# Attention's output turned by transposing transfers instead of on TensorE, with four reorderings around it, in an attention and mixture-of-experts kernel

### What is the reference?

```python
h = _layernorm(x)                                   # x: (64, 256, 256) f32
q, k, v = heads(h @ wq + bq), heads(ctx @ wk + bk), heads(ctx @ wv + bv)
attn = softmax(q @ k.T / sqrt(16) + neg(mask)) * group_prob
x = x + merge(attn @ v) @ wo + bo
xt = _layernorm(x).reshape(-1, 256)                 # 16384 tokens
top_w, top_i = top_k(softmax(xt @ gate_w + gate_b), 2)   # 32 experts, capacity 1229
ye = gelu(xe @ w1[e] + b1[e]) @ w2[e] + b2[e]       # per expert, 256 -> 1024 -> 256
x = x + sum of the two experts' rows, weighted
```

### Which lines change?

`att` is no longer transposed on TensorE and split from PSUM. ScalarE and VectorE split it in place into two float16 halves in `att16`, and SyncE's queue turns both with two transposing transfers into `aT`, issued behind the spread of k. The output projection waits for these transfers. The gate's matmuls stand behind the second scores. The residual sum `x1` and its statistics stand earlier on VectorE, the second normalisation `xn2` earlier on ScalarE and its coefficients earlier on GpSimd; `row_lo`, the last input of the other transposing transfers (`x2T`), stands last on VectorE, behind the first unit's normalisation and the slots. The exponential of the gate moves to the next step.

```diff
@@ SyncE, behind the spread of k, ahead of the load of res
+                c = s.back(2)
+                if c.exists():
+                    sp.wait_ge(att_lo_done, c.n + 1)
+                    if after(c.n):
+                        sp.wait_ge(proj_done, c.n)
+                    for t in range(TT):
+                        sp.dma_start_transpose(out=aT[:, t, :, :], in_=att16[:, t, :]).then_inc(aT_turned, 16)
@@ GpSimd: scatter(e, first, count) issues the transfers first..first+count-1
                 group_probs(b, 0)
                 if e.exists():
-                    scatter(e, 1)
-
-                group_probs(b, 1)
+                    scatter(e, K, 1)
                 if c.exists():
                     pool.wait_ge(mv2_done, TT * (c.n + 1))
...
+                group_probs(b, 1)
+                if e.exists():
+                    scatter(e, K + 1, 1)
@@ ScalarE
-                if c.exists():
-                    act.wait_ge(aT_done, c.n + 1)
...
-                    act.activation(aT_hi[...], ps_b[:, :], ACT.Copy).then_inc(aT_hi_done, 1)
+                if e.exists():
+                    act.wait_ge(top_done, e.n + 1)
...
+                        ins = act.activation(wrd[:, e.par, t, 1:2], top[:, t, 0:1], ACT.Exp, bias=top[:, t, 1:2], scale=-1.0)
+                    ins.then_inc(edl_done, 1)
                 probs_copy(b, -2)
...
                 probs_copy(b, 0)
+                if c.exists():
+                    act.wait_ge(nb2_done, c.n + 1)
...
+                        ins = act.activation(xn2[:, t, :], x1[:, c.par, t, :], ACT.Identity, bias=nb2[:, t:t + 1], scale=rs2[:, t:t + 1])
+                    ins.then_inc(xn2_done, 1)
                 if b.exists():
                     exp_unit(b, 2)
...   (q_hi)
+                if o.exists():
+                    act.wait_ge(norm_done, UNITS * (o.n + 1))
+                    if after(o.n):
+                        act.wait_ge(aT_turned, 16 * TT * o.n)
+                    act.activation(att16[:, :, 0:D], att[:, o.par, :, :], ACT.Copy).then_inc(att_hi_done, 1)
                 probs_copy(b, 1)
-                if d.exists():            (the exponential of the gate, to wrd)
...
-                    (xn2)
@@ TensorE
-                    pe.wait_ge(aT_lo_done, c.n + 1)
+                    pe.wait_ge(aT_turned, 16 * TT * (c.n + 1))
...
-                            three(po, aT_hi[:, t, k, :], aT_lo[:, t, k, :], w_hi[:, 3, k, :], w_lo[:, 3, k, :], k == 0, False)
+                            three(po, aT[:, t, k, :], aT[:, t, 2 + k, :], w_hi[:, 3, k, :], w_lo[:, 3, k, :], k == 0, False)
...
+                probs_T(b, -1)
+                if b.exists():
+                    scores(b, 1)
                 if d.exists():            (the gate's matmuls)
                     pe.wait_ge(x2T_turned[d.par], 16 * TT * (d.pair + 1))
...
-                probs_T(b, -1)
-                if b.exists():
-                    scores(b, 1)
...
                 probs_v(b, 0)
-                if o.exists():
-                    pe.wait_ge(norm_done, UNITS * (o.n + 1))
-                    if a.exists():
-                        pe.wait_ge(q_lo_done, a.n + 1)
-                    for t in range(TT):
-                        for k in range(DC):
-                            ins = pe.transpose(ps_b[...], att[:, o.par, t, P * k:P * k + P], ident)
-                    ins.then_inc(aT_done, 1)
@@ VectorE: the new order within a step ("att_lo" is new; the rest is moved)
-  sums(-1), aT_lo, least(0), inverses(-1), v32, stats, normalise(-3), aggregate, sums(0), cT_lo, lg, least(1),
-  inverses(0), k_lo, top, x1, normalise(-2), stats of x1, xnT_lo, least(2), sums(1), aggregate of x1, inverses(1),
-  topi, normalise(-1), picks, sums(2), inverses(2), least(3), q_lo, cs, row_lo, slots, normalise(0), idx
+  sums(-1), least(0), inverses(-1), v32, stats, normalise(-3), aggregate, sums(0), cT_lo, x1, least(1), lg,
+  inverses(0), stats of x1, k_lo, normalise(-2), aggregate of x1, top, xnT_lo, least(2), sums(1), inverses(1),
+  topi, normalise(-1), picks, sums(2), inverses(2), att_lo, least(3), q_lo, cs, normalise(0), slots, idx, row_lo
+                    dve.tensor_tensor(att16[:, :, D:2 * D], att[:, o.par, :, :], att16[:, :, 0:D], ALU.subtract).then_inc(att_lo_done, 1)
```

More of the change, by code:

```diff
@@ L192, in moe_kernel @@
         att = sb("att", [P, 2, TT, D])
-        aT_hi = sb("aT_hi", [P, TT, DC, P], F16)
-        aT_lo = sb("aT_lo", [P, TT, DC, P], F16)
+        att16 = sb("att16", [P, TT, 2 * D], F16)
+        aT = sb("aT", [P, TT, 4, P], F16)
         res = sb("res", [P, 2, TT, D])
@@ L273, in moe_kernel @@
         pv_done, norm_done = sem("pv_done"), sem("norm_done")
-        aT_done, aT_hi_done, aT_lo_done = sem("aT_done"), sem("aT_hi_done"), sem("aT_lo_done")
+        att_hi_done, att_lo_done, aT_turned = sem("att_hi_done"), sem("att_lo_done"), sem("aT_turned")
         proj_done, x1_done = sem("proj_done"), sem("x1_done")
@@ L469, in group_probs, with scatter @@
                                    bcast(gp[:, bb.par, (j % UNITS) // DC, :], 1, HC), ALU.mult).then_inc(mult_done, 1)
-            def scatter(e, t):
-                for k in range(K):
-                    n = K * t + k
+            def scatter(e, first, count):
+                for n in range(first, first + count):
+                    t = n // K
                     pool.indirect_dma_start(
@@ L489, in one_step @@
                 if e.exists():
-                    scatter(e, 0)
+                    scatter(e, 0, K)
                 if a.exists():
@@ L605, in one_step @@
             def one_step(s):
-                a, b, c, d, o = s, s.back(1), s.back(3), s.back(4), s.back(2)
-                if c.exists():
-                    act.wait_ge(aT_done, c.n + 1)
-                    if after(c.n):
-                        act.wait_ge(proj_done, c.n)
-                    act.activation(aT_hi[:, :, :, :].rearrange("p t c q -> p (t c q)"), ps_b[:, :], ACT.Copy).then_inc(aT_hi_done, 1)
+                a, b, c, e, o = s, s.back(1), s.back(3), s.back(5), s.back(2)
+                if e.exists():
+                    act.wait_ge(top_done, e.n + 1)
+                    if after(e.n - 1):
+                        act.wait_ge(scattered[e.par], 16 * TT * K * e.pair)
+                    for t in range(TT):
+                        ins = act.activation(wrd[:, e.par, t, 1:2], top[:, t, 0:1], ACT.Exp, bias=top[:, t, 1:2], scale=-1.0)
+                    ins.then_inc(edl_done, 1)
                 probs_copy(b, -2)
@@ L646, in one_step @@
                 probs_copy(b, 0)
+                if c.exists():
+                    act.wait_ge(nb2_done, c.n + 1)
+                    if after(c.n):
+                        act.wait_ge(row_lo_done, c.n)
+                    for t in range(TT):
+                        ins = act.activation(xn2[:, t, :], x1[:, c.par, t, :], ACT.Identity, bias=nb2[:, t:t + 1], scale=rs2[:, t:t + 1])
+                    ins.then_inc(xn2_done, 1)
                 if b.exists():
@@ L655, in one_step @@
                                    scale=1.0 / WS).then_inc(q_hi_done, 1)
-                probs_copy(b, 1)
[L657 to L660, removed]
-                    for t in range(TT):
-                        ins = act.activation(wrd[:, d.par, t, 1:2], top[:, t, 0:1], ACT.Exp, bias=top[:, t, 1:2], scale=-1.0)
-                    ins.then_inc(edl_done, 1)
-                if c.exists():
[L666 to L671, removed]
+                if o.exists():
[3 more added lines that the diff above has]
+                    act.activation(att16[:, :, 0:D], att[:, o.par, :, :], ACT.Copy).then_inc(att_hi_done, 1)
+                probs_copy(b, 1)
+                if c.exists():
                     act.wait_ge(xn2_done, c.n + 1)
@@ L827, in one_step @@
                     ins.then_inc(ctxT_done, 1)
+                probs_T(b, -1)
+                if b.exists():
+                    scores(b, 1)
                 if d.exists():
                     pe.wait_ge(x2T_turned[d.par], 16 * TT * (d.pair + 1))
-                    if c.exists():
-                        pe.wait_ge(aT_lo_done, c.n + 1)
+                    pe.wait_ge(q_lo_done, min(s.n, NB))
                     for t in range(TT):
@@ L892, in one_step @@
                 probs_v(b, 0)
-                if o.exists():
-                    pe.wait_ge(norm_done, UNITS * (o.n + 1))
-                    if a.exists():
-                        pe.wait_ge(q_lo_done, a.n + 1)
-                    for t in range(TT):
-                        for k in range(DC):
-                            ins = pe.transpose(ps_b[:, P * (DC * t + k):P * (DC * t + k + 1)], att[:, o.par, t, P * k:P * k + P], ident)
-                    ins.then_inc(aT_done, 1)
                 if a.exists():
@@ L1056, in normalise @@
                 if (j % UNITS) == 0 and after(bb.n - 1):
-                    dve.wait_ge(aT_done, bb.n - 1)
+                    dve.wait_ge(att_lo_done, bb.n - 1)
```

(41 more changed lines are left out.)

### Where does the old version spend its time?

How to read it: one execution, slowest core, us unless ns; L and a number is a source line. 1 busy time by engine, 2 the same in 40 slices (tenths; PEclk the granted TensorE clock), 3 DMA queues, 4 the chain that set the end, 5 groups by cost and what they waited for, 6 DMA issues and landing times.

```text
span 2921.9 us, 73177 instructions
## 1 busy us (share of the span) xinstructions
PE 2806.5 (96%) x26626; PEld 2147.6 (74%) x26626; DVE 2064.4 (71%) x5461; ACT 1709.6 (59%) x4291; POOL 1808.2 (62%) x2188
## 2 busy tenths in 40 slices
PE   6999999999999999669999999999999999999998
PEld 5888888888888888546776767677676777767676
DVE  5888888888888888646666566666756666575664
ACT  5888888888888888524444444444444444444443
POOL 3666666666677666556556565665656566555654
PEclk9999999999999999879999999999999999999999
DMA  2443333333333333265567577667656567666652
GB/s 72 113 118 92 91 87 90 87 90 90 91 91 92 88 88 91 72 127 123 112 129 119 115 126 113 127 117 128 120 115 129 107 129 118 122 123 118 124 110 32
DMA packets 506299, 308.79 MB, mean 106 GB/s; under 512 B 354508, under 2 KB 454580, under 8 KB 505908
## 3 DMA queue, kind: packets, MB, share of 16 engines
q1 hardware_dynamic: 436820, 221.48, 32.0%
q0 software_dynamic: 69120, 82.62, 19.8%
HBM read 164.67 MB, written 76.02 MB: 82 GB/s over the span
## 4 chain that ended last, share of the span: by engine, by line
PE 55%; issue 1%; DVE 1%; DMA 1%; ACT 1%; POOL 0%; SPq 0%; ACTq 0%; POOLq 0%; DVEq 0%
PE ps_s L742 9%; PE ps_s L743 9%; PE ps_s L744 9%; PE ps_t L744 6%; PE ps_t L743 6%; PE ps_t L742 6%; PE ps_v L743 3%; PE ps_v L744 3%; PE ps_v L742 3%; PE ps_c L743 1%; PE ps_c L744 1%; PE ps_c L742 1%; DVE sb_z L1263 0%; ACT sb_g L691 0%; PE ps_b L924 0%
## 5 line engine op out<-in xcount | busy, mean ns | idle before, releaser
L691 ACT ACTIVATE sb_g<-ps_s,sb_b1e 128x512 f32<-128x512 f32 (+1 forms) x768 | 458.7, 602 | 403.3 <-PE ps_s L744 397.8
L590 ACT ACTIVATE sb_xg<-ps_s,sb_mn 128x77 f32<-128x77 f32 x2048 | 469.4, 341 | 160.9 <-DVE sb_mn L1027 158.7
L742 PE MATMUL ps_s<-sb_xT,sb_w_hi 128*128 128x512 f16 (+1 forms) x1536 | 519.9, 339 | 38.7 <-DMA sb_xT<-sb_xg 28.0
L543 POOL DMA_INDIRECT out_x<-sb_y,sb_toki x320 | 508.2, 1588 | 58.9 <-issue 58.9
L743 PE MATMUL ps_s<-sb_xT,sb_w_hi 128*128 128x512 f16 (+1 forms) x1536 | 518.1, 337 | 0.0
L744 PE MATMUL ps_s<-sb_xT,sb_w_lo 128*128 128x512 f16 (+1 forms) x1536 | 518.1, 337 | 0.0
L542 POOL TENSOR_TENSOR sb_spare<-sb_spare 1x1 f32<-1x1 f32 x320 | 186.4, 583 | 521.7 <-ACT sb_y L701 521.7
L701 ACT ACTIVATE sb_y<-sb_z,sb_eww 128x256 f32<-128x256 f32 x320 | 162.8, 509 | 537.7 <-DVE sb_z L1263 537.7
L1243 DVE TENSOR_TENSOR sb_h_lo<-sb_g,sb_h_hi 128x512 f16<-128x512 f32 (+1 forms) x768 | 450.6, 587 | 26.4
L467 POOL TENSOR_TENSOR sb_xg<-sb_xg,sb_gp 128x616 f32<-128x616 f32 x256 | 355.9, 1390 | 157.1 <-ACT sb_xg L590 152.7
L744 PE MATMUL ps_t<-sb_w_hi,sb_h_lo 128*128 128x256 f16 x1536 | 418.7, 273 | 0.0
(11 more groups left out here) (174 smaller groups left out, 6712.6 us busy)
## 6 DMA issues: line engine op xcount, KB each, us to landing
sb_w1st<-in_w SPq DMA_DIRECT2D x32, 1024.0 KB, 5.3
sb_w2st<-in_w SPq DMA_DIRECT2D x32, 1024.0 KB, 5.8
sb_xin<-in_x SPq DMA_DIRECT2D x64, 256.0 KB
sb_res<-in_x SPq DMA_DIRECT2D x64, 256.0 KB, 3.2
out_x<-sb_x SPq DMA_DIRECT2D x64, 256.0 KB, 3.3
token_rows<-sb_rows SPq DMA_DIRECT2D x64, 256.0 KB, 2.7
sb_kblk<-sb_kc SPq DMA_DIRECT2D x512, 9.6 KB, 1.9
sb_xg<-token_rows,sb_gidx POOLq DMA_INDIRECT x320, 3.3
```

The source lines that it names most:

```text
L543: pool.indirect_dma_start(out, bass.IndirectOffsetOnAxis(toki[0:n, e % NW_SLOTS, j:j + 1], 0), y[0:n, i, :], None, compute_op=ALU.add).the ...
L590: ins = act.activation(ex[:, j % 2, SK * h:SK * h + SK], ps_s[:, h // HB, SK * (h % HB):SK * (h % HB) + SK], ACT.Exp, bias=mn[:, j % 2, h: ...
L691: act.activation(g32[:, f % 2, 0:n], up_bank(f)[:, 0:n], ACT.Gelu, bias=b1e[:, par, f:f + 1], scale=1.0 / WS).then_inc(gelu_done, 1)
L742: pe.matmul(o, a_hi, b_hi, start=first, stop=False)
```

### What were the times without the change?

| what | value |
|---|---|
| time, median of 3 runs (lowest to highest) | 2919.54 us (2919.42 to 2922.18) |
| profiled execution: own time, span | 2923.75 us, 2921.9 us |
| PE / PEld busy over the span | 96% / 74% |
| DVE / ACT / POOL busy over the span | 71% / 59% / 62% |
| PE busy in 400 to 800 us (attention) | 391.82 of 400 us |
| DVE / ACT / POOL busy in 400 to 800 us | 338.38 / 328.50 / 277.44 us |
| granted TensorE clock in 400 to 800 us | 1.00 |
| one attention step around 600 us | 18.46 us |

### What did the forecast say?

TensorE was taken to bound the attention stage: 0.90 us saved a step less 0.3 us of waits leaves 0.6 us, 38 us over 64 batches, less about 4 us of drain, giving 2884 us, between 2858 and 2916 us.

### Faster or slower?

Slower: a run takes 1.6% more time than it did.

The changed kernel takes 2970.18 us (2962.73 to 2973.12, 4 runs) against 2920.86 us, a ratio of 1.0164, 95% interval 1.0151 to 1.0176: 49 us slower, where 36 us faster was forecast. The experts' stage is as long as before; its first matmul starts at 1317.2 us of the span instead of 1267.5. So the whole loss lies in the attention stage. Between 300 and 1100 us a step, taken from one row_lo to the next, has 19.10 us on average, before 18.54 us. In the stretch 100 to 300 us the granted clock is 0.95 where it was 1.00, a mixture of 2.4 and 1.2 GHz, and TensorE is busy for 183.87 us there instead of 194.83. Over 0 to 1150 us the clock is 0.98 instead of 1.00; as it has only the two levels, TensorE lost by it at most 2% of this stretch, about 23 us (an estimate from these two rows).

What follows compares the result with a forecast made beforehand.

Steps and rivals of the forecast that it cites:

- TensorE sets the pace: Attention stage: TensorE is busy 391.82 of 400 us, a step of 18.46 us has hardly a gap, other engines at most 85%.
- taking the transposes of att off it frees 0.90 us a step: TensorE after the probability-times-v matmuls: 1.95 us until the next matmul becomes 1.05 us, at most 58 us over 64 batches.
- The high and the low half cost ScalarE and VectorE what they cost before: Splitting att: ScalarE and VectorE still make one high and one low half each, passes about 0.65 us, nothing saved.
- The new transfers reach the projection just in time or 0.1 to 0.2 us late: att's transposing transfers on SyncE's queue: landing at 620.8 us, projection due at 620.7 us.
- x2T's transposes begin about 1 us later and the gate waits about 0.2 us: SyncE's queue: x2T's transposes begin near 619.1 us and land near 624.3 or later; gate due near 624.1 us.
- The losses that the forecast put at 0.3 us a step altogether: Attention step: waits for the new transfers and for x2T, and xn2 ahead of the third exponentials, together eat 0.3 us.
- The strongest way to the other side: SyncE's queue: four transposes a step land x2T 1.5 us later, losing 0.90 and another 0.4 us; about 2945 us; slower 0.13.

### Why was the prediction wrong?

The main cause of the slowdown is that the reordering put two passes of VectorE under a product of GpSimd. The pass row_lo, moved to the end of the step, begins together with GpSimd's multiplication of the probabilities and takes 1.90 us instead of 0.68; the new pass att_lo meets the multiplication for the third unit and takes 1.12 us instead of 0.69. Letting GpSimd go second in both places brought both to 0.69 us and the kernel from 2970 to 2902 us. The second cause is SyncE's queue, where the new pair of transposes, a load and a store stand ahead of the transposes that feed the gate. Issuing that load and that store ahead of the new pair gave 33 us by itself (2937 us) and 27 us with the collisions out (2875 us). With the collisions in, the late row_lo sets the start of the gate's transposes in 35 of 42 steps, and what the load and the store cost is the landing, 3.6 us from issue instead of 2.8; only with the collisions out does the queue set the start.

Point by point:

- *TensorE sets the pace, and taking the transposes of att off it frees 0.90 us a step, at most 58 us.* The gain held, the pace did not: in the changed kernel TensorE is busy for only 373.92 of 400 us and waits for the others. With both losses mended a step takes 17.67 us against 18.54, 0.87 us less, and TensorE is busy for 395.78 of 400 us. The kernel is then 44 us faster than before; the rest of the 56 us that 64 such steps make is lost outside the steady stretch, and what costs it there stays open.
- *The high and the low half cost ScalarE and VectorE what they cost before.* This step failed. It took the length of a pass (0.65 us) from where it stood before and did not ask what runs on GpSimd in its new place; row_lo was not even counted as changed, and att_lo reads two SBUF tiles where the low half before it read one and a PSUM bank. The passes became 1.22 and 0.43 us longer, and behind each stands a least for which ScalarE's exponentials wait. By the Trainium skill, "SBUF — State Buffer", section "Who interferes with whom", a VectorE instruction with two SBUF inputs contends with a GpSimd instruction that reads SBUF, and the order of issue decides which of the two blocks. The trace agrees: row_lo is issued second and ends 0.55 us after the product's end, and it took 0.69 us in the same place once it went first.
- *The new transfers reach the projection just in time or 0.1 to 0.2 us late.* This held: TensorE waited 1.0 us for them in 800 us, in steps that the other losses had made longer, and 8.4 us over 45 steps, 0.19 us a step, in the kernel with both losses mended.
- *x2T's transposes begin about 1 us later and the gate waits about 0.2 us.* The wait came, but its size was off, 27.5 us over 42 steps or 0.65 us a step, and so was the path in most steps: the queue waited for row_lo, which the forecast did not count, ahead of x2T's transposes in 35 of 42. That the queue by itself can hold x2T is true: two idle transposes and the wait that times them, added to the kernel before, cost it 40 us. The losses that the forecast put at 0.3 us a step altogether came to about 1.4 us (19.10 against 17.67).
- *The strongest way to the other side was the queue, 2945 us, at a chance of 0.13.* It is real, but it was only the smaller of the two causes; the larger was not on the list.

What stays open: how the 62 to 68 us split between the two collisions. Freeing row_lo alone gave 20 us when it was put back and 27 us when the product waited for it; freeing att_lo alone was not tried. Open too is how much went through the clock, which over 0 to 1150 us is 0.98 as changed and 1.00 both before and with both losses mended. It is not needed for a loss: the kernel with the two idle transposes lost its 40 us at a clock of 1.00 over the same stretch.

### What carries over to other kernels?

When a change moves an element-wise pass with two SBUF inputs on VectorE, lay GpSimd's timeline beside its new place: a collision shows as a longer instruction and in no list of waits, so compare mean durations of unchanged instructions between two traces first. Where the other engine has slack, one semaphore that lets VectorE go first mends it. A new transfer on an in-order queue can also delay what stands behind it, by a later start or by a later landing: move what is already able to start ahead of it, and check that what is put back is not needed sooner.

### What did the runs show of the hardware?

Two transposing transfers of 128x512 float16 hold SyncE's queue for 2.52 us in one step of the changed kernel and for up to 3.44 us in a step with both losses mended, a load of 256 KB for 0.58 us. What a VectorE pass loses to GpSimd's product can be read from the timeline: row_lo began with 1.35 us of the product left on average and became 1.22 us longer, att_lo with 0.57 us left and became 0.43 us longer. The collision also works the other way: GpSimd's first mask instruction, which stands behind the product that att_lo meets, took 0.65 us instead of 0.32 in the changed kernel, and 0.32 us again once att_lo went first. The step is sensitive to any late input: with the load of res and the store of x1 issued behind the gate's transposes and the collisions out, x1 waited 1.3 us in each step for res, and 2902 us became 2962 us.
